# Adding gathered tiles two at a time on TensorE in a graph-network layer (1 core)

## The chip, the cores and the metric

The kernel runs on one core of a Trainium2 chip. The metric is the device time of one launch in microseconds (us). Before the change the median of three runs is 1709.66 us (1708.26 to 1711.62).

The engines have these names in the profile: PE is TensorE's matrix products and PEld its weight loads, DVE is VectorE, ACT is ScalarE, POOL is GpSimd, SP is SyncE, which only issues plain DMAs here.

## The reference

The layer works on 12,500 nodes with 128 features and on 212,500 edges (100,000 in both directions and one loop per node), sorted by their target node.

```python
h = relu(layernorm(x))
msg = relu(h[src] @ W1a.T) @ W1b.T            # one message per edge
sums = segment_sum(msg, dst)                  # 12,500 sums of messages
agg = layer_norm(sums / max(cnt, 1), ln1_g, ln1_b)
fx = layer_norm(h + (h - agg) * w, ln2_g, ln2_b)
out = x + relu(concat([fx, agg]) @ W2a.T) @ W2b.T
```

Since a message depends on its source node alone, the kernel computes `relu(h @ W1a.T)` once per node, adds up these rows per target node, and multiplies the sums by `W1b` afterwards.

## The kernel before

**First stage (to about 103 us).** SP loads `x` in 14 batches. VectorE and ScalarE normalise, TensorE turns and multiplies, and SP writes the rows `relu(h @ W1a.T)` into a table `messages` in the device's memory. The edges' indices are turned into columns and their keys are made.

**Second stage.** The edges lie in 1,661 tiles of 128. They are taken in 36 periods of 46 tiles, and 5 tiles are left at the end. In each period the first 10 tiles are "dense": instead of fetching their messages, TensorE builds 0/1 matrices from the keys (`build`, L637, out of `ones_hot`, which VectorE makes at L1110 and L1111), ScalarE copies them to the tensor `blocks` (L803), and TensorE multiplies them with all messages, which stay on the chip in three bf16 parts (`apply`, L649, 98 products of 385 columns per period). The other 36 tiles are "gathered": GpSimd fetches each tile's 128 rows from the table with an indirect DMA (`gather`, L479) into the tensor `gh`, and TensorE adds it up with one fp32 product of 64 columns (`add_tile`, L625, out of `gh`) whose moving operand, a 0/1 matrix of the targets in a window of 64 nodes, VectorE makes (`ready_hot`, L1118). An fp32 product stands in the trace as two weight loads and two matmuls. Of the 1,301 gathered tiles 71 are not fetched ("raw": the message is computed on the spot, L607, L611, L860), so there are 1,230 gathers.

Six gathered tiles make a chunk (217 chunks, s = 0 to 216, the last with 5 tiles). A chunk starts with a product for its counts (`begin_chunk`, L617), adds its tiles k = 0 to 5 into one PSUM region, and VectorE then adds the region to the sums (`add_chunk`, L1132). There are four buffers for chunks: GpSimd, which works through its gathers in order, waits before chunk s until TensorE has counted `chunk_used` to s - 3, that is, until the last product of chunk s - 4.

**Third stage, interleaved.** As soon as all edges of a tile of 128 nodes are added up, that tile `t` is finished in steps over 16 ticks: turning (L574), the sums (L578, L579), turning again (L583), mixing (L587, L588), turning (L592), the hidden layer (L596, L597), the projection (L601), with statistics on VectorE and copies on ScalarE in between; SP stores the rows and loads those of the next tile. All of these products are fp32.

**What sets the order.** Every engine has its own program, written as a loop over ticks p = 0 to 1317, one gathered tile per tick (`END` = 1301). In a tick TensorE first adds the gathered tile p (s = p // 6, k = p % 6), then does the steps of the node tiles, the raw message, a `build` (10 in every 18 ticks, at L637) and two to five products of `apply`. An engine does its instructions strictly in the order written and waits with semaphores: `add_tile` for the landing of its gather (`got`), `build` for VectorE's matrix and for ScalarE's copy of the one before. In the last period (from tick 1260, where the last dense block has to be ready earlier) `apply` has four or five products in each of the ticks 1262 to 1281; after tick 1283 neither builds nor applies are left.

## Time and profile before

| | |
|---|---|
| median of 3 runs | 1709.66 us |
| the profiled execution's own time | 1713.34 us |
| its span, first to last instruction | 1711.5 us |
| TensorE's mean granted clock | 0.965 |
| busy: PE / PEld / DVE / ACT / POOL | 1471.0 / 1250.8 / 1094.3 / 805.0 / 1259.9 us |

The profile is of one execution. Its span is 1.84 us shorter than its own time. Busy time counts an engine's own instructions; of a gather it is the time in which GpSimd prepares it, not the transfer. The waits say what ended an engine's idle time; "issue" is idle time that nothing in the profile ended. In the timeline neighbouring instructions of one kind are merged with their count; a pair of records whose shown times overlap is one pipelined sequence, so that costs are read from start to start.

### The profile page before, as it was taken

To read this page: it belongs to the slowest core of one execution; us is meant where nothing else is said; L and a number is where in the kernel's file an instruction comes from. 1 tells how busy PE (TensorE), PEld (TensorE's weight loads), DVE (VectorE), ACT (ScalarE), POOL (GpSimd) and SP (SyncE) were. 2 spreads that over 40 slices of the span, in tenths; PEclk is the share of its full clock that TensorE was granted. 3 is DMA by queue.
4 is the path that set the end of the run, shared out by engine and by line. 5 is a ranking of instruction groups with operands and counts; after the bars stand their busy time and mean duration, and the time that the engine had idled before them with its cause. 6 is when DMAs were issued, how large, how long until landed. Compare 5 with 4: busy or idle time off the path is not lost.

```text
span 1711.5 us, 32386 instructions
## 1 busy us (share of the span) xinstructions
PE 1471.0 (86%) x10382; PEld 1250.8 (73%) x10382; DVE 1094.3 (64%) x3755; ACT 805.0 (47%) x1845; POOL 1259.9 (74%) x1310
## 2 busy tenths in 40 slices
PE   4625999899899899899999888989988888999897
PEld 3514888777777777777777777778777777777776
DVE  6796666666666566566666666666666666666654
ACT  4745445444444444444444444444444444444442
POOL 7763777777777777777777777777777777777773
PEclk8956999999999999999999999999999999999996
DMA  8710222222222222222222222222222222222221
GB/s 228 218 42 25 57 60 61 62 61 60 62 62 59 59 62 62 58 63 62 59 63 61 62 60 63 61 60 63 63 61 59 62 62 58 63 63 62 60 59 42
DMA packets 101549, 115.05 MB, mean 67 GB/s; under 512 B 26566, under 2 KB 80570, under 8 KB 101386
## 3 DMA queue, kind: packets, MB, share of 16 engines
q0 software_dynamic: 41632, 85.35, 19.2%
q1 hardware_dynamic: 59754, 27.67, 5.9%
q8 instruction: 85, 1.39, 0.4%
q14 instruction: 78, 0.64, 0.1%
HBM read 100.10 MB, written 12.82 MB: 66 GB/s over the span
## 4 chain that ended last, share of the span: by engine, by line
POOL 66%; issue 21%; DVE 6%; PE 5%; ACT 1%; DMA 0%; DVEq 0%; SPq 0%; ACTq 0%
POOL gh L479 66%; PE ps L537 1%; PE ps L649 1%; DVE blocks L1061 1%; DVE mem L1100 1%; DVE mem L1096 1%; DVE st L1032 0%; PE ps L528 0%; PE ps L625 0%; DMA gh<-in_src_dram 0%; ACT mem L790 0%; PE ps L511 0%; PE ps L587 0%; DMA gh<-messages,idx 0%; PE ps L637 0%
## 5 line engine op out<-in xcount | busy, mean ns | idle before, releaser
L479 POOL DMA_INDIRECT gh<-messages,idx x1230 | 1187.9, 966 | 403.2 <-issue 381.9
L649 PE MATMUL ps<-mem,blocks 128*120 128x385 bf16 x3528 | 781.0, 328 | 0.0
L803 ACT CAST blocks<-ps 128x600 bf16<-128x600 f32 (+1 forms) x720 | 466.7, 648 | 637.5 <-PE ps L637 632.6
L625 PEld LDWEIGHTS ps<-gh 128*128 128x128 f32 x2602 | 435.7, 192 | 151.8 <-DMA gh<-messages,idx 124.1
L625 PE MATMUL ps<-gh 128*128 128x64 f32 x2602 | 466.9, 262 | 58.2 <-DMA gh<-messages,idx 55.8
L649 PEld LDWEIGHTS ps<-mem,blocks 128*120 128x120 bf16 x3528 | 440.2, 134 | 53.7 <-issue 0.2
L637 PE MATMUL ps<-ones_hot 128*128 128x300 bf16 (+1 forms) x1440 | 302.2, 292 | 121.3 <-DVE ones_hot L1111 72.2
L1111 DVE TENSOR_SCALAR ones_hot<-iota_r,key_high 128x600 bf16<-128x600 f16 (+1 forms) x720 | 273.6, 384 | 12.4 <-PE ps L637 12.3
L637 PEld LDWEIGHTS ps<-ones_hot 128*128 128x128 bf16 x1440 | 120.0, 104 | 162.8 <-DVE ones_hot L1111 118.3
L1132 DVE TENSOR_TENSOR nodes<-nodes,ps 128x128 f32 x217 | 62.5, 288 | 205.0 <-PE ps L625 186.3
L1124 DVE TENSOR_REDUCE hot_sum<-gh 128x64 f32<-128x384 f32 (+1 forms) x217 | 172.8, 796 | 1.8 <-issue 0.4
L1118 DVE TENSOR_TENSOR gh<-iota_n,key 128x384 f32<-128x384 f32 (+1 forms) x217 | 119.9, 553 | 1.4 <-issue 1.4
L1176 DVE BATCH_NORM_STATS2 st<-ps 128x6 f32<-128x128 f32 x98 | 29.3, 299 | 140.0 <-PE ps L579 140.0
L1110 DVE TENSOR_SCALAR ones_hot<-iota_l,key_low 128x128 bf16<-128x128 bf16 x360 | 93.5, 260 | 2.3 <-PE ps L637 2.3
L617 PEld LDWEIGHTS ps<-hot_sum,ones 128*128 128x128 f32 x434 | 77.4, 191 | 6.8
L470 POOL DMA_INDIRECT mem<-in_x_dram,idx x61 | 60.0, 983 | 18.6 <-issue 18.6
L617 PE MATMUL ps<-hot_sum,ones 128*128 128x64 f32 x434 | 71.8, 247 | 0.0
L831 ACT ACTIVATE small<-mv,eps 128x1 f32<-128x1 f32 x98 | 29.0, 295 | 66.4 <-DVE mv L1198 66.4
L1196 DVE BATCH_NORM_STATS2 st<-ps 128x6 f32<-128x128 f32 x98 | 29.3, 299 | 44.2 <-PE ps L588 39.1
L1213 DVE TENSOR_TENSOR nodes<-ps,nodes 128x128 f32<-128x128 f32 x96 | 26.0, 271 | 41.0 <-PE ps L601 40.9
L840 ACT ACTIVATE nodes<-ps 128x128 f32<-128x128 f32 x96 | 26.8, 279 | 46.8 <-PE ps L597 46.8
L813 ACT ACTIVATE nodes<-nodes,nm_all,rs_all 128x128 f32<-128x128 f32 x96 | 47.4, 494 | 0.4 <-DMA nodes<-in_x_dram 0.4
(184 smaller groups left out, 1671.0 us busy)
## 6 DMA issues: line engine op xcount, KB each, us to landing
gh<-messages,idx POOLq DMA_INDIRECT x1230, 2.5
nodes<-in_x_dram SPq DMA_DIRECT2D x95, 64.0 KB
out_dram<-nodes SPq DMA_DIRECT2D x95, 64.0 KB
mem<-in_x_dram SPq DMA_DIRECT2D x13, 448.0 KB
messages<-mem SPq DMA_DIRECT2D x12, 448.0 KB
mem<-in_x_dram,idx POOLq DMA_INDIRECT x61
messages<-blocks SPq DMA_DIRECT2D x2, 448.0 KB
gh<-in_src_dram SPq DMA_DIRECT2D x1, 768.0 KB
```

The source lines that it names most:

```text
L470: nc.gpsimd.indirect_dma_start(out=x_src[:, g, :], out_offset=None, in_=x, in_offset=bass.IndirectOffsetOnAxis(ap=index, axis=0)).then_inc ...
L479: return nc.gpsimd.indirect_dma_start(out=gat[:, s % 4, k * D:(k + 1) * D], out_offset=None, in_=table, in_offset=bass.IndirectOffsetOnAxi ...
L617: nc.tensor.matmul(psC[s % 2], ones[:, :], hot_sum[:, s % 4, :], start=True, stop=True)
L625: last = nc.tensor.matmul(psS[s % 2], gat[:, s % 4, k * D:(k + 1) * D], hot[:, s % 4, k, :], start=k == 0, stop=k == n - 1)
L637: last = nc.tensor.matmul(psA[:, i, 0:n], low[:, j, :], R[:, b % 2, i * n:(i + 1) * n], start=True, stop=True)
L649: last = nc.tensor.matmul(psD, A[:, int(h), hi - HIS[h][0], :], parts[:, hi, 0:3 * D + 1], start=hi == 0, stop=hi == NT - 1)
L803: nc.scalar.copy(A[:, h, 0:2 * n, j * DWIN:(j + 1) * DWIN].rearrange("p (b i) c -> p b i c", b=2), psA[:, :, 0:n * DWIN].rearrange("p b (i ...
L1110: nc.vector.tensor_scalar(low[:, j, :], iota_l[:, :], key_low[:, at:at + 1], None, ALU.is_equal)
L1111: nc.vector.tensor_scalar(R[:, b % 2, 0:(hi1 - hi0) * DWIN], iota_r[:, hi0 * DWIN:hi1 * DWIN], key_high[:, at:at + 1], None, ALU.is_equal) ...
L1118: nc.vector.tensor_tensor(hot[:, s % 4, 0:n, :], win.unsqueeze(1).broadcast_to([P, n, WIN]), key[:, a:a + n].unsqueeze(2).broadcast_to([P, ...
L1124: nc.vector.tensor_reduce(hot_sum[:, s % 4, :], hot[:, s % 4, 0:chunk_tiles(s), :].rearrange("p k w -> p w k"), AX.X, ALU.add).then_inc(ho ...
L1132: nc.vector.tensor_tensor(both[:, side, :, ds(at, WIN)], both[:, side, :, ds(at, WIN)], psSC[s % 2], ALU.add).then_inc(sums_set, 1)
```

## The change

In the loop over ticks TensorE no longer adds tile p in tick p. In an odd tick it adds the two tiles p - 1 and p one after the other, in an even one none. Chunks begin at multiples of 6, so the pairs are tiles 0 and 1, 2 and 3, 4 and 5 of a chunk; the counts' product stays in the chunk's first tick. The very last tile (p = `END` - 1 = 1300, k = 4) has no partner and is added alone in its even tick. Nothing else is edited; VectorE, ScalarE, GpSimd and SP keep their instructions and their order.

```diff
                         s, k = p // CH, p % CH
                         if k == 0:
                             begin_chunk(s)
-                        add_tile(s, k)
+                        if k % 2 or p == END - 1:
+                            for i in range(k // 2 * 2, k + 1):
+                                add_tile(s, i)
                     for t, o in nodes_at(p):
```

On TensorE the first chunk stands as follows before (L617 counts, L625 gathered tiles, L637 `build`, L649 `apply`; the number behind x counts products).

```order
L617 MATMUL ps<-hot_sum,ones 128x64
L625 MATMUL ps<-gh 128x64 x2
L637 MATMUL ps<-ones_hot 128x288 x2
L625 MATMUL ps<-gh 128x64
L637 MATMUL ps<-ones_hot 128x288 x2
L649 MATMUL ps<-mem,blocks 120x385 x3
L625 MATMUL ps<-gh 128x64
L649 MATMUL ps<-mem,blocks 120x385 x3
L625 MATMUL ps<-gh 128x64
L637 MATMUL ps<-ones_hot 128x288 x2
L649 MATMUL ps<-mem,blocks 120x385 x3
L625 MATMUL ps<-gh 128x64
```

And now, the same place on TensorE.

```order
L617 MATMUL ps<-hot_sum,ones 128x64
L625 MATMUL ps<-gh 128x64 x2
L637 MATMUL ps<-ones_hot 128x288 x4
L649 MATMUL ps<-mem,blocks 120x385 x3
L625 MATMUL ps<-gh 128x64 x2
L649 MATMUL ps<-mem,blocks 120x385 x3
L637 MATMUL ps<-ones_hot 128x288 x2
L649 MATMUL ps<-mem,blocks 120x385 x3
L625 MATMUL ps<-gh 128x64 x2
```

Tile 2, which stood between two builds, has moved behind the second build and three applies; tiles 2 and 3, and 4 and 5, now follow each other directly.

Near the end of TensorE's program, from tick 1283 on, where only gathered tiles and steps of node tiles are left, this stands before (L592, L574, L596, L597, L601, L578, L579 are steps of node tiles, L658 and L659 place the last dense sums).

```order
L617 MATMUL ps<-hot_sum,ones 128x64
L625 MATMUL ps<-gh 128x64
L592 MATMUL ps<-ident,nodes 128x128
L625 MATMUL ps<-gh 128x64
L574 MATMUL ps<-ident,nodes 128x128
L658 MATMUL ps<-spot,d_sum 128x128
L659 MATMUL ps<-spot,d_sum 128x128
L625 MATMUL ps<-gh 128x64
L596 MATMUL ps<-nodes,w_T 128x128
```

And now, the same place.

```order
L617 MATMUL ps<-hot_sum,ones 128x64
L592 MATMUL ps<-ident,nodes 128x128
L625 MATMUL ps<-gh 128x64 x2
L574 MATMUL ps<-ident,nodes 128x128
L658 MATMUL ps<-spot,d_sum 128x128
L659 MATMUL ps<-spot,d_sum 128x128
L596 MATMUL ps<-nodes,w_T 128x128
```

The tile that stood ahead of L592 has moved behind it, and the tile ahead of L596 has moved to the next tick.

## Rows read from the trace of the kernel before

**Rows 1.** The page, engines (busy us, share, instructions) and the chain that ended last, by engine
```profile
PE 1471.0 (86%) x10382; PEld 1250.8 (73%) x10382; DVE 1094.3 (64%) x3755; ACT 805.0 (47%) x1845; POOL 1259.9 (74%) x1310
POOL 66%; issue 21%; DVE 6%; PE 5%; ACT 1%; DMA 0%; DVEq 0%; SPq 0%; ACTq 0%
```

**Rows 2.** Line L479, the gathers: duration, starts; time to landing
```profile
L479 POOL DMA_INDIRECT gh<-messages,idx x1230: 940/944/2145, 103.5 to 1685.6; - x176
DMA to landing us min/median/max: 2.4/2.5/4.5
```

**Rows 3.** Groups by line, L479 in 1200:1400, 1400:1600, 160:1686: busy us, mean ns
```profile
L479 POOL DMA_INDIRECT gh<-messages,idx x158 | 153.1, 969 | 48.2 <-issue 48.2
...
L479 POOL DMA_INDIRECT gh<-messages,idx x159 | 152.4, 958 | 48.5 <-issue 48.5
...
L479 POOL DMA_INDIRECT gh<-messages,idx x1204 | 1160.5, 964 | 366.9 <-issue 366.6 <-PE ps L625 0.3
```

**Rows 4.** Who waited for whom, POOL: us in total, times, longest us
```profile
POOL gh L479 <- issue: 381.9, 1228, 8.0
POOL gh L479 <- PE ps L625: 21.3, 2, 21.0
```

**Rows 5.** Busy time by stretch, 200:1600: length, then PE, PEld, DVE, ACT, POOL
```profile
200.00:1600.00 1400.00, 1269.77 (x9068) 1079.46 (x9066) 891.71 (x3074) 656.11 (x1527) 1063.88 (x1104) 1.00 0.23 61
```

**Rows 6.** Who waited for whom, TensorE, 200:1600
```profile
PE ps L625 <- DMA gh<-messages,idx: 53.2, 110, 2.1
```

**Rows 7.** Who waited for whom, TensorE, 1645:1672
```profile
PE ps L637 <- DVE ones_hot L1111: 1.0, 1, 1.0
```

**Rows 8.** The timeline of TensorE, the last ticks: start us, us, instruction [idle before]
```profile
1672.94 0.33 PE L592 MATMUL ps<-ident,nodes 128*128 128x128 f32 x1 [0.53 <-DVE nodes L1205]
...
1677.29 0.46 PE L578 MATMUL ps<-w_T,nodes 128*128 128x128 f32 x2 [0.73 <-ACT blocks L818]
...
1679.72 0.77 PE L578 MATMUL ps<-w_T,nodes 128*128 128x128 f32 x2 [0.37 <-ACT blocks L818]
...
1692.59 0.46 PE L578 MATMUL ps<-w_T,nodes 128*128 128x128 f32 x2 [0.18 <-ACT nodes L818]
...
1693.29 0.43 PE L625 MATMUL ps<-gh 128*128 128x64 f32 x2
```

**Rows 9.** The timeline of TensorE, single tiles and pairs, both clocks
```profile
1655.26 0.33 PE L625 MATMUL ps<-gh 128*128 128x64 f32 x2
1655.42 0.28 PE L583 MATMUL ps<-ident,nodes 128*128 128x128 f32 x1
...
1671.41 0.55 PE L625 MATMUL ps<-gh 128*128 128x64 f32 x4
1671.80 0.39 PE L617 MATMUL ps<-hot_sum,ones 128*128 128x64 f32 x2
...
1689.37 0.95 PE L625 MATMUL ps<-gh 128*128 128x64 f32 x4
1690.12 0.74 PE L601 MATMUL ps<-w_T,nodes 128*128 128x128 f32 x2
```

**Rows 10.** The timeline of TensorE, the first chunk
```profile
148.94 0.66 PE L637 MATMUL ps<-ones_hot 128*128 128x288 bf16 x2 [14.05 <-DVE ones_hot L1111]
149.40 0.53 PE L625 MATMUL ps<-gh 128*128 128x64 f32 x2
150.48 0.64 PE L637 MATMUL ps<-ones_hot 128*128 128x288 bf16 x2 [0.56 <-ACT blocks L803]
...
151.88 0.53 PE L625 MATMUL ps<-gh 128*128 128x64 f32 x2
152.20 1.17 PE L649 MATMUL ps<-mem,blocks 128*120 128x385 bf16 x3
```

**Rows 11.** The timeline, one stretched gather
```profile
167.98 0.54 DVE L1118 TENSOR_TENSOR gh<-iota_n,key 128x384 f32<-128x384 f32 x1
168.22 1.12 POOL L479 DMA_INDIRECT gh<-messages,idx  x1 [0.30 <-issue]
```

## The prediction

> **What bounds the kernel now.** I read the chain of waits first. TensorE has the most busy time, 1471.0 us, but the chain that ended last is made of GpSimd to 66%, with 21% of "issue" and only 5% of TensorE [rows 1]. So the page's busiest engine is not the one to follow: the gathers are. Each takes 0.944 us in the median and 0.30 us lie between two (48.2 us for 158), a pitch of 1.25 us, and they run from 103.5 to 1685.6 us [rows 2, 3].
>
> The next question is whether GpSimd ever waits for TensorE, which frees its buffers. It does twice, 21.0 us for the first chunk and 0.3 us once later, 21.3 us in all [rows 4]. After the restart behind that first wait the gathers run at their own pace to the end. A gather lands about 2.5 us after its issue [rows 2], and GpSimd needs a buffer again only four chunks later; a chunk takes some 7.1 us (1,230 gathers in 217 chunks at 1.25 us), so TensorE would have to fall some 15 to 20 us behind before GpSimd notices.
>
> Then TensorE itself: from 200 to 1600 us it is busy 1269.77 of 1400 us [rows 5], so 130 us are idle, 53.2 us of them in front of a gathered tile that had not landed [rows 6]. There it follows the gathers. This ends near 1645 us: from there to 1672 us its only wait is one of 1.0 us for VectorE [rows 7]. The last gather starts at 1685.6 us and lands near 1688.1, but its tile is added at 1693.29 [rows 2, 8]. So two places are not GpSimd's: the first chunk, which holds GpSimd up, and the last 65 us or so, where TensorE and the chain of the last node tiles set the end.
>
> **The change part by part.** No instruction is added or removed on any engine; half of the gathered tiles are added one tick later, and two weight loads that stood apart now stand in one run.
>
> *Price of a joined pair.* A single tile takes 0.16 us from start to start (1655.26 to 1655.42), two in a row 0.39 us (1671.41 to 1671.80) [rows 9]: 0.07 us more than two singles. At the lower clock it is 0.75 us (1689.37 to 1690.12) [rows 9] against twice 0.32 (151.88 to 152.20) [rows 10]: 0.11 us more. Before, a chunk has one run of two fp32 products (counts and tile 0) and five singles: 0.39 + 5 x 0.16 = 1.19 us. Now it has the counts alone and three pairs: 0.16 + 3 x 0.39 = 1.33 us. That is 0.14 us per chunk and 30 us over 217 chunks. From below, a pair could cost nothing more where a node step's fp32 product stood beside the tile already; from above it is these 30 us.
>
> The Trainium skill has the rule behind this on "TensorE: Matmul & The Clock Gate" (Part 2, Step-by-step): TensorE pulls a weight load ahead of the matmul in flight, so that the next weights load while the current matmul runs. It speaks against the change, since a long apply then covers the first load of a single tile, while a short gathered product covers little of the load behind it. The trace agrees with 0.39 us against 0.32. By the rule alone, with TensorE as the bound, all 30 us would be lost; by the waits they are not.
>
> *Where these 30 us are hidden.* From 200 to 1600 us there are about 197 chunks, so 28 us against 130 us of idle time, or against the 53.2 us of waiting for gathers alone [rows 5, 6]. They only make these waits shorter; GpSimd behind them has its three chunks of reserve. I cost this part at nothing. If that cover were gone the price would be the 28 us. Nor does the wait for two tiles cost anything: GpSimd issues in order, so the second tile is the later one, and TensorE waited for it before as well. What is queued behind it is only the odd tick's work; the even tick's work now goes ahead of its tile, and VectorE's `add_chunk`, which waits for tile 5, gets it at the same place.
>
> *The first chunk.* Here GpSimd waits for tile 5 of chunk 0. TensorE starts on a build at 148.94 us, adds tile 2 at 149.40 while it has to wait for ScalarE's copy anyway, and goes on at 150.48 after 0.56 us of idle time [rows 10]. Now tile 2 stands behind that second build: the wait is longer by the tile's 0.32 us, and the tile's 0.32 us are paid later. Two pairs at the lower clock add 2 x 0.11. Together 0.5 us, and all the gathers behind start that much later: +0.5 us on the path. Bounds: 0.2 us (the pairs alone) and 0.8.
>
> *The last period.* From 1645 us on TensorE is full. About 3.5 chunks until the applies end, at 0.14 us: +0.5 us. Bounds 0 and 0.5.
>
> *The last ticks.* After tick 1283 TensorE waits for the node steps, and the gathered tiles fill these waits. Three waits stand where a tile of an even tick stood ahead of them or in their cover: L592 (0.53 us), L578 (0.73 us) and L578 (0.37 us) [rows 8]. The wait then grows by the tile, and the tile comes behind it: 0.16 us at the first and about 0.27 at the others (a tile takes longer after fp32 steps), 0.7 us. In ticks 1298 and 1299 it goes the other way: the turning comes ahead of two tiles, which cover the wait of 0.18 us at L578. I take +0.5 us. Bounds: -0.5 us, if this holds in other even ticks too, and +1.5, if each of some six even ticks loses a tile's time.
>
> *The gathers' own length.* The kernel has a second term here, and it is larger than all of these. Gathers take 964 ns in the mean from 160 to 1686 us, but 944 in the median [rows 2, 3]: 20 ns over 1,204 gathers are 24 us. They are a few long ones, and the timeline shows why: VectorE's 0.54 us comparison for a chunk began at 167.98, the gather at 168.22 us, and the gather took 1.12 us, 0.18 more than the median [rows 11]. So an operation of VectorE that is under way when a gather begins stretches it. VectorE's own order is unchanged, but its operations start on TensorE's signals, which move by tenths of a microsecond against the gathers.
>
> The Trainium skill says on "SBUF — State Buffer" (Who interferes with whom) that GpSimd and VectorE share a pair of ports, which one holds for a whole instruction while the other is blocked, and that an operation of VectorE with two inputs in SBUF contends with one of GpSimd that reads SBUF. The trace agrees with the 0.18 us. The page gives no direction for this change; it says only that who starts first decides.
>
> Bounds from the rows: the stretches of 200 us lie between 958 and 969 ns [rows 3], which for 1,204 gathers at -6 and +5 ns is -7 and +6 us. I take 0, since the mean is over seven such stretches with TensorE at many distances from the gathers, and nothing favours one side.
>
> *The sum.* 0.5 + 0.5 + 0.5 + 0 = +1.5 us. The profiled execution took 1713.34 us (a span of 1711.5 us and 1.84 around it), so 1714.8; it lies 3.7 us above the median of 1709.66 us, and from that median the prediction is 1711.2 us.
>
> **The rivals.** A difference under 0.2%, 3.4 us, can't be told from none here.
>
> *A, the forecast: hidden.* GpSimd's pace stays within -4.9 and +1.9 us of the old one and the ends cost 1.5 us. For it: GpSimd's two waits [rows 4] and TensorE's idle time [rows 5].
>
> *B, slower: more gathers meet a VectorE operation.* The place is the start of each gather, the price about 0.2 us for each further meeting like the one shown [rows 11]. It decides from +1.9 us, some 10 more meetings, on top of the 1.5; that is 1.6 ns in the mean, from 964 to 965.6. At the 969 ns of the worst stretch the time is 1709.66 + 1.5 + 6 = 1717.2 us. For it: a small constant shift repeats in all 36 periods, so the meetings add up instead of averaging out. Against it: the seven stretches differ in both directions.
>
> *C, faster: fewer meetings.* At 958 ns it gives 1709.66 + 1.5 - 7 = 1704.2 us; it decides from -4.9 us, that is from 960 ns. For it: only one stretch is there now. Against it: it has to win back the 1.5 us first.
>
> *D, TensorE is the bound after all.* Then the 30 us of the pairs come on top: about 1740 us. Against it: 53.2 us of waiting for gathers [rows 6] and only 0.3 us of GpSimd's waiting after the start [rows 4]. (The Trainium skill's rule on weight loads, from the page named above, would give this if TensorE set the pace.)
>
> *E, the waits for tiles were the cost.* If TensorE's 53.2 us in front of tiles [rows 6] were on the path, half as many waiting points could give back up to half, 27 us: 1683 us. Against it: the chain has 5% of TensorE [rows 1]; a wait for an engine that is itself late can't be shortened by asking for it less often.
>
> **How the numbers follow.** A 0.58, B 0.25, C 0.13, D 0.02, E 0.02. Faster by over 0.2%: C and E, 0.15; within 0.2%: A, 0.58; slower: B and D, 0.27. The forecast alone runs from 1706.3 to 1713.1. The range reaches into B a little past its worst stretch, to 1718, and into C to near its best, to 1705: outside lie half of C, a quarter of B, D and E, near 2 in 10.
>
> **What would show it.** TensorE's busy time rises by up to 30 us while the span stays. The waits for gathers at L625 become about half as many and shorter in total. GpSimd's chain stays near 66%, with one wait of about 21.5 us for the first chunk and none later. The last gather starts near 1686.1 us plus or minus the change of L479's mean times 1,204, and the last tile is added some 5 to 6 us after its landing. I am wrong if GpSimd waits for TensorE in the middle, if L479's mean leaves 960 to 965.6 ns, or if the tail behind the last gather, 25.9 us now (1685.6 to the end of the span at 1711.5), changes by more than 2 us.

## The result, and the profile after

The changed kernel took 1719.97 us (median of 4 runs, 1715.21 to 1722.24), the kernel before 1710.31 us beside it (4 runs, 1708.26 to 1711.62): ratio 1.005, 95% interval 1.0034 to 1.0066. By the medians it is slower by 9.7 us; 1711.2 was predicted, and the time lies outside the range of 1705 to 1718. This is the direction of rival B; whether it is also B's mechanism is what the experiments ask.

The page of the changed kernel, engines and chain, answers to [rows 1]. (Lines behind 670 are two higher now: L1118 is L1120, L1111 is L1113, L1132 is L1134, L803 is L805.)

```profile
PE 1472.8 (86%) x10382; PEld 1261.8 (74%) x10382; DVE 1093.1 (64%) x3755; ACT 804.2 (47%) x1845; POOL 1262.7 (74%) x1310
POOL 66%; issue 21%; DVE 6%; PE 5%; ACT 1%; DMA 0%; DVEq 0%; SPq 0%; ACTq 0%
```

The chain is the old one. TensorE is busy for 1.8 us more, GpSimd for 2.8 us more. GpSimd's waits, the gathers' line, TensorE's busy time and its waits (both from 200 to 1600 us) answer to [rows 4, 2, 5, 6].

```profile
POOL gh L479 <- issue: 382.3, 1229, 8.0
POOL gh L479 <- PE ps L625: 20.7, 1, 20.7
```
```profile
L479 POOL DMA_INDIRECT gh<-messages,idx x1230: 938/944/2146, 104.7 to 1688.2; - x176
```
```profile
200.00:1600.00 1400.00, 1269.38 (x9064) 1089.71 (x9063) 891.05 (x3073) 654.16 (x1524) 1064.15 (x1103) 0.99 0.23 61
```
```profile
PE ps L637 <- DVE ones_hot L1113: 48.8, 44, 1.7
PE ps L637 <- ACT blocks L805: 41.5, 127, 0.8
PE ps L625 <- DMA gh<-messages,idx: 34.1, 66, 1.9
```

The other two waits of TensorE in the kernel before, in the same stretch:

```profile
PE ps L637 <- DVE ones_hot L1111: 46.1, 47, 1.6
PE ps L637 <- ACT blocks L803: 23.8, 95, 0.7
```

GpSimd waits for TensorE once, for the first chunk, and never again: TensorE is not the bound. TensorE's waits for gathered tiles fell from 53.2 to 34.1 us, and those for ScalarE's copy of a build grew from 23.8 us (95 times) to 41.5 (127 times). That a tile no longer stands between two builds explains this, but was not tested alone. Both are off the path.

What is left is the gathers' length, from 1200 to 1400, from 1400 to 1600 and from 160 to 1690 us (mean ns is the number behind the comma; answers to [rows 3]).

```profile
L479 POOL DMA_INDIRECT gh<-messages,idx x157 | 152.3, 970 | 47.8 <-issue 47.8
...
L479 POOL DMA_INDIRECT gh<-messages,idx x158 | 152.6, 966 | 48.2 <-issue 48.2
...
L479 POOL DMA_INDIRECT gh<-messages,idx x1205 | 1163.0, 965 | 367.2 <-issue 367.2
```

The stretch that had 958 ns before has 966 now, and the mean over the run has 965 in place of 964. That is too little for 9.7 us, and one pair of profiles can't tell more: the profiled execution of after took 1715.21 us, the fastest of its four, that of before 1713.34, above all of its runs. So the measure below is taken over all profiles of the study. I call **stretch** the sum, over the 1,207 gathers behind the first wait, of what each took above 0.944 us; with the mean of a row it is (mean - 944) times the count. The last column counts the gathers held by the comparison L1118, whatever its line number in that kernel. The runs are explained below.

| kernel | ratio to the kernel before, run beside it (95%) | span us | stretch us | of it at L1118 |
|---|---|---|---|---|
| before, in its first profile | 1 | 1711.5 | 23.9 | 12.8 |
| r1_before | 1.0004 (0.9995, 1.0012) | 1708.3 | 20.8 | 12.0 |
| r2_ends | 1.0003 (0.9992, 1.0014) | 1706.3 | 19.5 | 9.8 |
| r2_before_split | 1.0006 (0.9994, 1.0017) | 1706.4 | 17.2 | 9.2 |
| changed kernel, first profile | 1.005 (1.0034, 1.0066) | 1713.4 | 25.5 | 13.7 |
| r1_pairs | 1.0055 (1.0043, 1.0067) | 1713.6 | 28.1 | 16.6 |
| r2_middle | 1.0048 (1.0034, 1.0062) | 1717.2 | 30.7 | 18.8 |
| r2_pairs_split | 1.0063 (1.0049, 1.0077) | 1714.8 | 24.7 | 13.4 |
| r1_before_quiet | 0.9895 (0.9882, 0.9908) | 1687.2 | 1.4 | - |
| r1_pairs_quiet | 0.991 (0.9897, 0.9924) | 1691.8 | 4.9 | - |
| r3_not45 | 1.0016 (1.0007, 1.0026) | 1712.4 | 25.0 | 12.8 |
| r3_only45 | 1.0031 (1.0021, 1.0042) | 1715.2 | 27.0 | 15.9 |
| r3_before_late | 1.0041 (1.0027, 1.0055) | 1714.2 | 30.6 | 19.8 |
| r3_pairs_late | 1.0094 (1.0078, 1.0109) | 1718.8 | 32.5 | 22.2 |
| r4_before_wait | 1.0002 (0.9993, 1.0011) | 1707.2 | 20.2 | 13.3 |
| r4_pairs_wait | 1.0018 (1.0009, 1.0027) | 1708.9 | 20.0 | 9.1 |
| r4_before_first | 1.0083 (1.0069, 1.0096) | 1722.2 | 36.5 | 26.2 |
| r4_pairs_first | 1.009 (1.0077, 1.0104) | 1721.5 | 33.4 | 21.0 |
| r5_before_phase | 0.9966 (0.9953, 0.998) | 1702.5 | 15.4 | 3.2 |
| r5_pairs_phase | 0.9983 (0.9972, 0.9994) | 1708.5 | 17.5 | 7.2 |

Over the twenty profiles the stretch runs from 1.4 to 36.5 us, and span less stretch stays between 1683.6 and 1691.0 us. GpSimd's idle time between these gathers is 367.5 us in every one of them, to 0.1. So the gathers' length is what the kernels differ in. For the change itself, the four profiles with all or nearly all pairs (after, r1_pairs, r2_middle, r2_pairs_split) have a mean span of 1714.8 us and a stretch of 27.3; the four without pairs in the middle (before, r1_before, r2_ends, r2_before_split) 1708.1 and 20.4. The spans differ by 6.6 us and the stretch by 6.9, of which 4.7 are L1118's; the restart behind the first wait is 0.6 us later, the tail behind the last gather 0.9 us shorter. (The medians of all runs differ by more, 9.5 to 9.7 us: the profiled executions of after and r1_pairs were the fastest of theirs.)

### The profile page after: what moved, and what is told of

It reads as the page before. It is cut to its first block, busy times and chain, and to the rows that moved or that the text cites. A ratio compares the mean times of both kernels' runs of the same rounds, so it can differ in the third digit from the quotient of the medians.

```text
span 1713.4 us, 32386 instructions
## 1 busy us (share of the span) xinstructions
PE 1472.8 (86%) x10382; PEld 1261.8 (74%) x10382; DVE 1093.1 (64%) x3755; ACT 804.2 (47%) x1845; POOL 1262.7 (74%) x1310
## 4 chain that ended last, share of the span: by engine, by line
POOL 66%; issue 21%; DVE 6%; PE 5%; ACT 1%; DMA 0%; DVEq 0%; SPq 0%; ACTq 0%
POOL gh L479 66%; PE ps L537 1%; PE ps L649 1%; DVE blocks L1063 1%; DVE mem L1102 1%; DVE mem L1098 1%; PE ps L625 0%; PE ps L528 0%; DVE st L1034 0%; DMA gh<-in_src_dram 0%; ACT mem L792 0%; PE ps L511 0%; PE ps L637 0%; PE ps L587 0%; ACT mem L796 0%
## 5 line engine op out<-in xcount | busy, mean ns | idle before, releaser
L479 POOL DMA_INDIRECT gh<-messages,idx x1230 | 1189.4, 967 | 403.0 <-issue 382.3
L649 PE MATMUL ps<-mem,blocks 128*120 128x385 bf16 x3528 | 774.6, 329 | 0.0
L805 ACT CAST blocks<-ps 128x600 bf16<-128x600 f32 (+1 forms) x720 | 465.6, 647 | 628.4 <-PE ps L637 624.6
L649 PEld LDWEIGHTS ps<-mem,blocks 128*120 128x120 bf16 x3528 | 444.9, 134 | 58.0 <-issue 0.3
L625 PEld LDWEIGHTS ps<-gh 128*128 128x128 f32 x2602 | 384.9, 193 | 72.7 <-DMA gh<-messages,idx 51.8
L637 PE MATMUL ps<-ones_hot 128*128 128x300 bf16 (+1 forms) x1440 | 303.4, 293 | 141.5 <-DVE ones_hot L1113 74.1
L625 PE MATMUL ps<-gh 128*128 128x64 f32 x2602 | 389.4, 266 | 37.0 <-DMA gh<-messages,idx 34.5
L1113 DVE TENSOR_SCALAR ones_hot<-iota_r,key_high 128x600 bf16<-128x600 f16 (+1 forms) x720 | 270.8, 380 | 13.2 <-PE ps L637 13.1
L637 PEld LDWEIGHTS ps<-ones_hot 128*128 128x128 bf16 x1440 | 118.1, 102 | 212.9 <-DVE ones_hot L1113 157.1
L1134 DVE TENSOR_TENSOR nodes<-nodes,ps 128x128 f32 x217 | 62.7, 289 | 214.7 <-PE ps L625 205.1
L1120 DVE TENSOR_TENSOR gh<-iota_n,key 128x384 f32<-128x384 f32 (+1 forms) x217 | 119.8, 552 | 1.4 <-issue 1.4
L1112 DVE TENSOR_SCALAR ones_hot<-iota_l,key_low 128x128 bf16<-128x128 bf16 x360 | 97.6, 271 | 1.5 <-PE ps L637 1.5
L617 PEld LDWEIGHTS ps<-hot_sum,ones 128*128 128x128 f32 x434 | 77.9, 192 | 6.8
L617 PE MATMUL ps<-hot_sum,ones 128*128 128x64 f32 x434 | 72.1, 247 | 0.0
L824 ACT ACTIVATE small<-small 128x1 f32<-128x1 f32 x98 | 19.9, 203 | 62.1 <-DVE small L1187 62.1
```

The source lines that it names most:

```text
L479: return nc.gpsimd.indirect_dma_start(out=gat[:, s % 4, k * D:(k + 1) * D], out_offset=None, in_=table, in_offset=bass.IndirectOffsetOnAxi ...
L617: nc.tensor.matmul(psC[s % 2], ones[:, :], hot_sum[:, s % 4, :], start=True, stop=True)
L625: last = nc.tensor.matmul(psS[s % 2], gat[:, s % 4, k * D:(k + 1) * D], hot[:, s % 4, k, :], start=k == 0, stop=k == n - 1)
L637: last = nc.tensor.matmul(psA[:, i, 0:n], low[:, j, :], R[:, b % 2, i * n:(i + 1) * n], start=True, stop=True)
L649: last = nc.tensor.matmul(psD, A[:, int(h), hi - HIS[h][0], :], parts[:, hi, 0:3 * D + 1], start=hi == 0, stop=hi == NT - 1)
L805: nc.scalar.copy(A[:, h, 0:2 * n, j * DWIN:(j + 1) * DWIN].rearrange("p (b i) c -> p b i c", b=2), psA[:, :, 0:n * DWIN].rearrange("p b (i ...
```

## The experiments

The theories, by the letters that the expectations use. **G**: gathers are stretched by VectorE operations that are under way when they begin, and the pairs shift these operations' phase to the gathers (rival B). **T**: the cost is at the ends (first chunk, last ticks). **P** or **D**: the pairs' price holds TensorE, and through the buffers GpSimd. Within G: **L**, a lock, in which VectorE's work follows TensorE, which follows the landing of a chunk's tile 5, so that L1118 keeps its phase to the gathers; **C**, a cost in proportion to the number of pairs.

### Both kernels again, and without the comparisons

r1_pairs and r1_before are the two kernels unchanged.

> The changed kernel once more. Theory G (gathers stretched): the time above the kernel before, 5 to 10 us in the first runs, is in the mean length of the gathers between the restart behind the first chunk and the last gather; the mean is over 966 ns when the run takes 1719 us or more (each ns is 1.2 us). Theory T (the ends): the mean stays at 964 to 966 ns, the gathers take 1530 to 1532 us, and the first chunk or the time behind the last gather (25.2 us in the first profile) is several us longer. In either case the ratio is 1.003 to 1.007.

> The kernel before against itself: ratio 1.000 within 0.1%, 1709 to 1713 us. It gives a second profile of before: theory G expects a mean gather length of 962 to 965 ns, theory T says nothing of it and expects a time behind the last gather of 25 to 26 us.

Measured 1717.22 us against 1707.68 (1.0055), and 1.0004. The loss stands. In the two quiet kernels the comparisons (L1118 from chunk 4 on, L1110 and L1111 from block 20 on) are replaced by one-column memsets, so that this part of the computation is left out:

```diff
+                if b >= 2 * DN:
+                    nc.vector.memset(R[:, b % 2, 0:1], 0.0).then_inc(r_set, 1)
+                    return
...
+                    nc.vector.memset(hot[:, s % 4, 0, 0:1], 0.0).then_inc(hot_made, 1)
+                    return
```

> The kernel before without nearly all of VectorE's operations that were seen under way when a gather was stretched: from the fifth chunk on the comparison L1118, and from block 20 on L1110 and L1111, are replaced by a one-column memset (stale matrices are used, so this part of the computation is left out). Theory G: the mean gather length falls from 964 to about 948 ns, and the time by 1204 x 16 ns = 19 us, to about 1691 us. Theory T: the gathers may fall as well; it makes no claim on this run alone.

> The changed kernel without the same operations of VectorE. Theory G: the difference to the kernel before without them shrinks to the 1 to 2 us of the ends (0.1%). Theory T: the difference of 5 to 10 us between the two stays, since it has nothing to do with VectorE's operations. Theory P (TensorE holds GpSimd up): the difference stays too, and GpSimd shows waits for L625 behind the first chunk.

Measured 1689.71 (0.9895) and 1693.56 us (0.991). The gathers' group from 160 us on, of r1_before_quiet and of r1_pairs_quiet:

```profile
L479 POOL DMA_INDIRECT gh<-messages,idx x1205 | 1139.0, 945 | 367.2 <-issue 366.6 <-PE ps L625 0.6
```
```profile
L479 POOL DMA_INDIRECT gh<-messages,idx x1204 | 1141.4, 948 | 366.9 <-issue 366.6 <-PE ps L625 0.3
```

The mean falls to 945 and 948 ns. So the comparisons cost the kernel before some 18 us by stretching gathers, and without them the pairs cost 3.9 us in place of 9.5: G holds, and more than half of the loss goes over these operations. The 3.9 us are more than the 1 to 2 expected: r1_pairs_quiet keeps 3.5 us more stretch, and 3.1 of them are at the copy that shifts the sums (L1157 of the kernel before), which met 20 gathers there (4.5 us) and 8 in r1_before_quiet (1.4 us).

Here is a stretched gather in r1_pairs, and the same place three periods later (timeline, VectorE's comparison L1120 and GpSimd's gather; start us, duration us).

```profile
376.52 0.54 DVE L1120 TENSOR_TENSOR gh<-iota_n,key 128x384 f32<-128x384 f32 x1
376.73 1.14 POOL L479 DMA_INDIRECT gh<-messages,idx  x1 [0.30 <-issue]
...
505.08 0.54 DVE L1120 TENSOR_TENSOR gh<-iota_n,key 128x384 f32<-128x384 f32 x1
505.29 1.15 POOL L479 DMA_INDIRECT gh<-messages,idx  x1 [0.30 <-issue]
```

Both times L1120 begins 0.21 us ahead of the gather. The gather then lasts until about 0.82 us behind L1120's end (377.06 to 377.87). That is as if its own 0.944 us began 0.126 us before that end. VectorE's program repeats every period, and the phase often repeats with it: both lines are of the chunk's place s % 6 = 0. In r1_pairs L1120 held gathers in 25 of the 36 chunks of place 1 and in 4 of place 5; in r1_before it was 19 and 24.

### Where in the program

```diff
-                        if k % 2 or p == END - 1:
+                        if CH <= p < TICKS * (NP - 1):
+                            add_tile(s, k)
+                        elif k % 2 or p == END - 1:
```

This is r2_ends (single tiles from tick 6 to 1259); r2_middle has the condition reversed.

> The other part alone: pairs only in the first chunk (ticks 0 to 5) and from tick 1260 on. Theory G: +0 to +2 us on the kernel before; the terms of the prediction for these places sum to +1.5 us. Theory T: +6 to +9 us, all of the loss.

> One part of the change alone: pairs from the second chunk to the end of the last but one period (ticks 6 to 1259), single tiles in the first chunk and in the last period. Theory G (gathers stretched): most of the loss stays, +6 to +9 us on the kernel before, since 35 of 36 periods of gathers meet VectorE as in the changed kernel. Theory T (the ends): no loss, within 2 us of the kernel before.

Measured 1.0003 for the ends and 1.0048 for the middle. T falls: the loss is in the middle. The gathers' group of r2_ends and of r2_middle:

```profile
L479 POOL DMA_INDIRECT gh<-messages,idx x1204 | 1156.1, 960 | 366.9 <-issue 366.6 <-PE ps L625 0.3
```
```profile
L479 POOL DMA_INDIRECT gh<-messages,idx x1205 | 1168.2, 969 | 367.2 <-issue 367.2
```

9 ns over 1,205 gathers are 10.8 us; the spans differ by 10.9. GpSimd never waits for TensorE behind 160 us in r2_middle, so P and D fall too.

### Shorter operations

L1118 in three operations of two tiles each, L1111 in two halves; the same in both kernels.

```diff
-                nc.vector.tensor_tensor(hot[:, s % 4, 0:n, :], ...).then_inc(hot_made, 1)
+                for i in range(0, n, 2):
+                    m = min(2, n - i)
+                    last = nc.vector.tensor_tensor(hot[:, s % 4, i:i + m, :], ...)
+                last.then_inc(hot_made, 1)
```

> The kernel before with the same computation, but VectorE's comparison L1118 (0.55 us) in three operations of two tiles, and L1111 (0.38 us) in two halves, each some 0.21 us. A gather was only seen stretched where an operation began over 0.06 us before it and ended over 0.126 us behind its start, so one of 0.21 us has almost no place to do it. Theory G: the stretch of the gathers falls from 21 to 24 us to under 8 us and the time by 13 to 18 us, to some 1692 to 1696 us. A rival (VectorE pays): VectorE's added operations, some 1,150 at about 0.06 us, delay the builds or the sums so that TensorE falls behind, and the time gains under 5 us.

> The changed kernel with the same split. Theory G: the difference to the split kernel before falls to 0 to 4 us, as with the operations left out (3 us), since what the pairs cost is the meetings. Theory T and theory P (TensorE holds GpSimd up): the difference stays at 8 to 10 us.

Measured 1.0006 and 1.0063: no gain, and my expectation failed for both kernels: their difference, some 9 us, is what T and P had forecast, though T and P fall by r2_ends, r2_middle and GpSimd's waits. Two places in the timeline of r2_before_split:

```profile
385.37 0.68 DVE L1124 TENSOR_TENSOR gh<-iota_n,key 128x128 f32<-128x128 f32 x3
385.51 1.36 POOL L479 DMA_INDIRECT gh<-messages,idx  x1 [0.30 <-issue]
...
493.32 0.68 DVE L1124 TENSOR_TENSOR gh<-iota_n,key 128x128 f32<-128x128 f32 x3
493.39 1.03 POOL L479 DMA_INDIRECT gh<-messages,idx  x1 [0.30 <-issue]
```

Three pieces, without a gap, take 0.68 us where one operation took 0.55. The gather at 385.51 is held to the end of the third piece less 0.126 us (386.05 - 0.126 + 0.944 = 386.87), as if the three were one. The gather at 493.39 is held only as long as the first piece lasts. The second case is the more frequent one: 39 gathers were held to the end of the piece under way (3.0 us in all), 11 to the end of a later one (4.1 us), and I can't say what decides. So the pieces do let gathers in, but the stretch falls only to 17.2 us, with 5.6 us of it at the halves of L1111, and the restart came at 158.3 us in place of 155.8, which takes most of that back. That delay is a part of the rival's price (VectorE pays).

### Which pair

```diff
-                        if k % 2 or p == END - 1:
-                            for i in range(k // 2 * 2, k + 1):
+                        if k > 3:
+                            add_tile(s, k)
+                        elif k % 2:
+                            for i in range(k - 1, k + 1):
```

This is r3_not45, with the pairs (0, 1) and (2, 3) alone; r3_only45 has the pair (4, 5) alone.

> Pairs of tiles 0 and 1, 2 and 3 of each chunk; tiles 4 and 5 alone in their ticks, as before. Theory L (lock): VectorE's order in a chunk hangs on the tile that ends it, tile 5; when TensorE waits for that tile's landing (in 12 to 13% of chunks with singles, 25 to 43% with pairs) VectorE's work is in step with the gathers, and the comparison L1118 then begins within 0.4 us ahead of a gather's start again and again. With tile 5 in a tick of its own the share falls back, L1118 meets 55 to 67 gathers instead of 63 to 85, and the time is within 3 us of the kernel before. Theory C (cost): each joined pair costs TensorE time and pushes everything out of step alike, so two of three pairs keep two thirds of the loss, +5 to +6 us.

> Only tiles 4 and 5 of each chunk as a pair; tiles 0 to 3 in ticks of their own. Theory L: most of the loss, +5 to +9 us, with TensorE waiting at tile 5 in 25% of the chunks or more. Theory C: one third of the loss, about +3 us.

Measured 1.0016 and 1.0031. One pair of three takes more than two by the medians, where C wants twice as much from the two. By C the two pairs would cost two thirds of 0.55%, 1.0037, which lies far outside their interval (1.0007 to 1.0026). C falls. By the traces' records (a tile lands some 2.5 us behind its gather's start) TensorE adds tile 5 within 0.25 us of its landing in 11 to 13% of the chunks 30 to 209 whose tile 5 is fetched in before, r1_before, r2_ends and r3_not45, and in 20 to 43% in after, r1_pairs, r2_middle and r3_only45 (L expected 25% or more of the last, which has 20 to 21%). L1118's stretch by the chunk's place s % 6 goes along: the places 0 to 2 have 5.2 to 5.7 us in the first four and 10.5 to 14.0 in the others; place 5 goes the other way, from 2.4 to 4.8 us down to 0.4 to 1.5. So the pair (4, 5) shifts the phase of each place, and more places lose than win. Two things are left. The two intervals overlap (1.0021 to 1.0026), so how much is due to tile 5 alone isn't settled by these two. And L is not the whole account: in r2_pairs_split the share is only 5%, as in r2_before_split (6%), and yet the pairs cost some 9 us there.

### Work put ahead of L1118

A memset of 240 columns ahead of L1118 in the places 1 and 2 (pairs), two of 150 in the places 1 and 5 (before), to move L1118 by some 0.3 us.

```diff
+                if s % NCH in (1, 2):
+                    nc.vector.memset(spare[:, :], 0.0)
```

> The changed kernel, with a memset of 240 columns of a spare tile (some 0.25 us of VectorE, nothing else reads it) ahead of L1118 in the chunks s % 6 = 1 and 2, whose L1118 began 0.06 to 0.25 us ahead of a gather in 13 to 20 of 30 chunks. Theory L: pushed behind the gather's start they no longer stretch it; L1118's meetings fall by about 25 and the time by 4 to 6 us, to within 2 to 5 us of the kernel before, though VectorE does more. A rival (VectorE's work as such): the added 72 memsets change nothing or cost time.

> The kernel before, with two memsets (some 0.35 us together) ahead of L1118 in the chunks s % 6 = 1 and 5, where L1118 began 0.06 to 0.43 us ahead of a gather in 16 to 22 of 30 chunks. Theory L: meetings of L1118 fall from some 60 to 30 to 40, the stretch by 3 to 6 us, and the kernel is 3 to 6 us (0.2 to 0.35%) faster than before. The rival: no gain.

Measured 1.0094 and 1.0041: slower, against the expectation. The timeline of r3_pairs_late (L1123 is L1118, L480 the gathers):

```profile
306.69 0.26 DVE L1122 MEMSET spare<- 128x240 f32 x1
...
306.76 1.41 POOL L480 DMA_INDIRECT gh<-messages,idx  x1 [0.30 <-issue]
306.87 0.50 DVE L1123 TENSOR_TENSOR gh<-iota_n,key 128x384 f32<-128x384 f32 x1
```

The gather began 0.11 us ahead of L1123, which alone would not stretch it, but behind the memset's start; it lasted until L1123's end less 0.126 us plus 0.944 (1.43 us by that, 1.41 shown). The same holds for all 28 gathers that began in one of these memsets: with a memset directly ahead of L1118 the hold begins with the memset. But a row of operations doesn't simply hold as one, as r3_before_late with its two memsets shows (L1122 is L1118 there):

```profile
425.60 0.35 DVE L1121 MEMSET spare<- 128x150 f32 x2
425.73 0.95 POOL L480 DMA_INDIRECT gh<-messages,idx  x1 [0.30 <-issue]
425.87 0.49 DVE L1122 TENSOR_TENSOR gh<-iota_n,key 128x384 f32<-128x384 f32 x1
```

This gather began in the first memset and kept its 0.95 us, though the second memset and L1122 followed without a gap; five others did the same. Gathers that began in the second, or within 0.01 us ahead of it, were held to L1122's end. Why, and whether a memset holds by itself, no run tells. The edit moved L1118 but lengthened its hold, so it says nothing on L; that more held time makes both kernels slower agrees with G.

### Another place, or another signal, for L1118

First, L1118 ahead of `add_chunk` in the chunk's first tick, so that it doesn't follow tile 5.

```diff
+                        if p % CH == 0 and p // CH + 2 < NS:
+                            ready_hot(p // CH + 2)
                         if p % CH == 0 and 0 < p // CH < NS:
                             add_chunk(p // CH - 1)
...
-                        if p % CH == 1 and p // CH + 2 < NS:
-                            ready_hot(p // CH + 2)
```

> The kernel before with L1118 ahead of add_chunk in the same way. Theory L: TensorE waits for tile 5 less often here, so this place matters less: 0.998 to 1.002 of the kernel before, and the kernel with pairs and the same edit within 4 us of it. Theory C: the kernel with pairs stays 9 us slower than this one.

> Pairs as in the changed kernel, and L1118 stands ahead of add_chunk (L1132) in the chunk's first tick, not behind it in the second. Nothing is computed differently. Theory L (with pairs TensorE more often waits for tile 5's landing; add_chunk then begins in step with the gathers, and L1118, a fixed time behind it in each of the six positions, meets the start of a gather again and again): L1118 no longer hangs on tile 5, its starts spread over the gathers' pitch, about 35% of them (some 65 of 190) meet one as in the kernel before, and the time falls to 1.000 to 1.003 of the kernel before. Without L, if the meetings come with the pairs wherever L1118 stands: the time stays at 1.005. A third outcome: the new place has a lock of its own, and the stretch is far from both (under 6 or over 20 us for L1118); then what decides is the phase and not the pairs as such.

Measured 1722.69 (1.0083) and 1723.3 us (1.009). Both lose 14 to 15 us, the third outcome, and the pairs lose nothing more: 0.6 us lie between the two. The timeline of r4_before_first shows the new place:

```profile
1080.00 0.37 DVE L1111 TENSOR_SCALAR ones_hot<-iota_r,key_high 128x600 bf16<-128x600 f16 x1
1080.16 1.49 POOL L479 DMA_INDIRECT gh<-messages,idx  x1 [0.30 <-issue]
1080.28 0.55 DVE L1118 TENSOR_TENSOR gh<-iota_n,key 128x384 f32<-128x384 f32 x1
...
335.26 0.81 DVE L1124 TENSOR_REDUCE hot_sum<-gh 128x64 f32<-128x384 f32 x1
335.82 0.94 POOL L479 DMA_INDIRECT gh<-messages,idx  x1 [0.31 <-issue]
```

L1118 now often stands directly behind L1111, and this gather, which began 0.12 us ahead of L1118, was held to L1118's end. That is not the rule: of the gathers that began in an L1111 with L1118 directly behind it, 14 were held to L1118's end, all in these two kernels, and 88 only to L1111's (14 of them in these two kernels; all profiles but those of the split and the quiet kernels). What makes the kernels slow is that L1118's stretch is 26.2 and 21.0 us here. The last two rows are of an operation that does not hold: the sum L1124 was under way when the next gather began, and that one took 0.94. The Trainium skill says on "SBUF — State Buffer" (Who interferes with whom) that a `tensor_reduce` never contends with GpSimd on trn2; these rows agree, and over all profiles the 1,950 gathers that began well within L1124 are at most 0.05 us longer than 0.944.

Second, L1118 in its old place, but not before tile 2 of the running chunk has landed. In the traces of r1_before and r1_pairs a tile is added at the earliest 2.43 us behind its gather's start, a little under two pitches of 1.25 us, so a landing comes shortly ahead of a later gather's start.

```diff
                     dve.wait_ge(chunk_used, s - 3)
+                    dve.wait_ge(got[(s - 2) % 4][2], 16 * filled[s - 2, 2])
```

> The kernel before with the same wait ahead of L1118. Theory G: L1118's stretched gathers fall from 61 to 66 (12 to 13 us) to 20 to 30 (4 to 6 us), and the time falls by 6 to 8 us, to 0.995 to 0.997 of the kernel before, so that this one beats both kernels. Rival W: no gain, or a loss. The difference between the two kernels with the wait tells how much of the pairs' loss runs over L1118: by G and the lock at tile 5 (L) it is 2 to 5 us instead of 9.

> Pairs as in the changed kernel, and VectorE does not start the comparison L1118 before tile 2 of the running chunk has landed (its place in VectorE's order stays). Nothing is computed differently. In the traces a tile is added at the earliest 2.46 us after its gather began, which is two pitches of the gathers (2 x 1.247 us): a landing falls on the start of a gather. An L1118 that begins there no longer stands over the start of a gather, and in the trace such a one stretches nothing. In the run of the changed kernel the landing is still ahead of L1118 in about two chunks of three. Theory G (the gathers are stretched by VectorE operations that are under way when they begin): L1118's stretched gathers fall from 77 (16.6 us) to 25 to 40 (5 to 9 us), the restart and the tail stay, and the time falls by 7 to 11 us, from 1.0055 to 0.999 to 1.002 of the kernel before. Rival W (VectorE's new wait, some 1 us per chunk, holds up builds and so TensorE, which then holds up GpSimd): GpSimd waits for TensorE in the middle, and the time does not fall. Rival C (each pair costs in itself): the time stays at 1.005.

Measured 1.0002 and 1.0018: the pairs' loss over before fell from 9.5 to 2.5 us (1.8 us over the kernel before with the same wait), and the kernel before gained nothing, against the expectation. The timeline of r4_pairs_wait shows a comparison that waited, and one that did not have to:

```profile
371.85 0.60 DVE L1121 TENSOR_TENSOR gh<-iota_n,key 128x384 f32<-128x384 f32 x1
371.87 0.94 POOL L479 DMA_INDIRECT gh<-messages,idx  x1 [0.30 <-issue]
...
385.69 0.94 POOL L479 DMA_INDIRECT gh<-messages,idx  x1 [0.30 <-issue]
385.85 0.56 DVE L1121 TENSOR_TENSOR gh<-iota_n,key 128x384 f32<-128x384 f32 x1 [1.67 <-DMA gh<-messages,idx]
```

At 385.85 L1121 begins 0.16 us behind a gather's start and neither suffers. At 371.85 it begins 0.02 us ahead, the gather keeps its 0.94 us, and L1121 takes 0.60 us in place of 0.55. The Trainium skill says on "SBUF — State Buffer" (Who interferes with whom) that whoever issues first gets the shared pair of ports for the whole instruction while the other is blocked. The measurement decides: here the gather, which kept its 0.94 us, delayed L1121 by 0.05 us, not by its own length. Why the kernel before didn't gain: by place, L1118's stretch is 1.4 us in the places 0, 1, 2 and 4 together, and 11.9 in 3 and 5, where tile 2 had most often landed before.

So, third, tile 4's landing for these two places.

```diff
-                    dve.wait_ge(got[(s - 2) % 4][2], 16 * filled[s - 2, 2])
+                    k = 4 if s % NCH in (3, 5) and s > 6 else 2
+                    dve.wait_ge(got[(s - 2) % 4][k], 16 * filled[s - 2, k])
```

> The kernel before with the wait ahead of L1118 chosen by the chunk's place s % 6: for 3 and 5 the landing of tile 4 of the running chunk, for the others that of tile 2 as in r4_before_wait. Nothing is computed differently. There the landing of tile 2 was still ahead of L1118 in half or more of the chunks of the places 0, 1, 2 and 4, and their L1118 stretched the gathers by 1.6 us in all; in the places 3 and 5 it had passed (0% and 22% ahead) and they stretched them by 10.8 us. Tile 4's landing is 1.2 to 1.3 us ahead there. Theory G: the places 3 and 5 fall to some 1 us, L1118 in all to 2 to 5 us, and the time falls by 7 to 10 us, to 0.994 to 0.996 of the kernel before. Rival W (VectorE's wait now costs TensorE, or what follows L1118 falls on the gathers instead): 0.998 or more.

> The kernel with pairs and the same waits. In r4_pairs_wait the places 3 and 5 stretched the gathers by 5.1 and 0.5 us, the others by 1.9. Theory G: L1118 in all at 2 to 5 us, the time at 0.995 to 0.999 of the kernel before. Theory L (the pairs cost only over the phase of what hangs on tile 5): within 4 us of r5_before_phase. Theory C (the pairs cost as such): 9 us above it.

Measured 1704.86 (0.9966) and 1708.35 us (0.9983): both are faster than the kernel before, and r5_before_phase beats both kernels of this case. L1118 stretches 16 gathers (3.2 us) in r5_before_phase where it stretched 66 (12.0 us) in r1_before; the places 3 and 5 went from 11.9 us in r4_before_wait to 0.9. In r5_pairs_phase it keeps 7.2 us, more than the 2 to 5 expected. The gathers' group, VectorE's new wait, and what TensorE still waits for a tile from 200 to 1600 us, in r5_before_phase:

```profile
L479 POOL DMA_INDIRECT gh<-messages,idx x1203 | 1151.1, 957 | 366.6 <-issue 366.3 <-PE ps L625 0.3
```
```profile
DVE gh L1120 <- DMA gh<-messages,idx: 83.8, 86, 2.4
```
```profile
PE ps L625 <- DMA gh<-messages,idx: 4.7, 11, 0.7
```

VectorE now waits 83.8 us for landings, and TensorE hardly waits for a tile any more (4.7 us), so it runs later against the gathers (it waits for VectorE's matrices instead, 104.7 us where it was 46.1); GpSimd behind 160 us still waits for it only once, 0.3 us, as in the kernel before. Its reserve of three chunks covers the delay. The gain is 5.8 us, less than the 7 to 10 expected, since copies of the sums now meet 24 gathers (4.1 us) that met 5 to 8 before. The two kernels lie 3.5 us apart (4 or less by L, 9 by C).

## Why the prediction was wrong, point by point

- *What bounds the kernel*: right. The chain is as forecast, with one wait for the first chunk and no later wait of GpSimd for TensorE. The one wait is 20.7 us, where 21.5 were forecast and 21.0 measured before.
- *The pairs' 30 us hidden*: the cost on the path is nothing, as forecast, but not because waits took the price in. From 200 to 1600 us TensorE is busy 1269.38 us where it was busy 1269.77 [rows 5], so it is also idle as long as before, and no net price of the pairs shows. This is the term's lower bound ("a pair could cost nothing more"), not its 28 us. The waits only changed places: 19.1 us less in front of tiles, 17.7 more for ScalarE's copies, 2.7 more for VectorE's matrices. The forecast left out the last two, and they hurt nothing.
- *First chunk, last period, last ticks* (+1.5 us): neither shown nor contradicted as a sum; the local waits come near the forecast. The first chunk's second build waits 0.87 us where it waited 0.56, the forecast 0.32 more [rows 10], in the timeline of after:

```profile
150.19 0.66 PE L637 MATMUL ps<-ones_hot 128*128 128x288 bf16 x2 [14.06 <-DVE ones_hot L1113]
151.72 0.64 PE L637 MATMUL ps<-ones_hot 128*128 128x288 bf16 x2 [0.87 <-ACT blocks L805]
```

  The three waits of the last ticks grew by 0.22, 0.22 and 0.37 us, forecast 0.16, 0.27 and 0.27 [rows 8]:

```profile
1674.37 0.33 PE L592 MATMUL ps<-ident,nodes 128*128 128x128 f32 x1 [0.75 <-DVE nodes L1207]
...
1678.96 0.46 PE L578 MATMUL ps<-w_T,nodes 128*128 128x128 f32 x2 [0.95 <-ACT blocks L820]
...
1681.45 0.77 PE L578 MATMUL ps<-w_T,nodes 128*128 128x128 f32 x2 [0.74 <-ACT blocks L820]
```

  The ends alone measured +0.03% (r2_ends), 0.5 us with an interval from -1.4 to 2.4 us: 1.5 is inside it, and the tail did not grow (25.9 to 25.2 us). The restart is at 156.7 us where it was at 155.7, but the first gather already started 1.2 us later (104.7 and 103.5 us), in a stage that the change doesn't touch.
- *The gathers' own length*: the step that failed: "I take 0, since the mean is over seven such stretches with TensorE at many distances from the gathers, and nothing favours one side." The term was put at nothing; it measures +6.9 us of stretch over four profiles of each side. The place and the mechanism stood in the prediction, as rival B; the size did not: the timed loss of 9.5 to 9.7 us is larger than the +6 of the term's upper bound and the 1.5 together. Two things in the reasoning were wrong. The seven stretches of 200 us are not independent samples of the phase: the phase of a place often repeats from period to period (0.21 us at 376 and at 505 us; 25 of 36 chunks of one place and 4 of another), so a constant shift moves many periods together, as B said. And the bounds were taken from the spread of one program's own stretches, while a program with other waits or another order can have other phases altogether: the kernels that keep the comparisons span 957 to 974 ns.
- *What would show it*: "L479's mean leaves 960 to 965.6 ns" was too fine a test for one profile; after shows 965, r1_pairs 967.
- *Chances*: B, at 0.25, came true in direction and mechanism. One outcome doesn't tell whether 0.25 was too low. Its argument (a shift that repeats 36 times) was better than that of the zero, but it gives no sign, and C had the same argument on the other side.

What stays open: why the pairs shift the places 0 to 2 into the gathers' starts and not out of them. L's chain over tile 5 agrees with r3_only45 and with the kernels of r4 and r5, where the pairs lose less; it does not account for r2_pairs_split, and the records show no single place where the phase is set. No run explains why the shift was a loss and not a gain. Without L1118 and L1111, or with L1118 on another signal, 0.6 to 3.9 us of the pairs' loss are left (differences of two medians, each known to some 2 us); the 1.5 us of the ends and the copies' stretch are candidates and were not separated. A form of L1118 that holds no gather at all was not tried.

## What to carry to other kernels

When an in-order engine sets the pace and another engine's operations stretch its instructions by standing over their starts, a change that adds no work can cost time by moving phases; in a program that repeats, such a shift need not average out. I could not read its sign from the old trace, so forecast it with a wide range on both sides. Sum the excess over the median duration on the bounding engine first: here it is 20 us of 1,710, as much as GpSimd's one wait for TensorE. A wait for the pacing engine's own event can put such operations where they do less harm: r5_before_phase gained 5.8 us, since the waiting engine had time to spare.

## What the runs showed of the hardware that was not expected

- A gather (an indirect DMA's preparation on GpSimd) is stretched by L1118 if it begins about 0.06 us or more behind L1118's start and more than 0.126 us ahead of its end; it then ends 0.82 us behind L1118's end. In the profiles with L1118 in one piece all 838 such gathers were stretched, 835 of them to within 0.012 us of this. Where no operation of VectorE stood directly ahead of L1118, none of the 300 gathers that began up to 0.2 us ahead of L1118 was; a gather that is first lengthens L1118 by about 0.05 us.
- An operation directly ahead of L1118 can make the hold begin earlier: a memset always did (28 of 28 gathers in r3_pairs_late), L1111 in 14 gathers of some 100, a piece of the split L1118 in 11 of 50. What decides is open.
- Held by: comparisons with two inputs in SBUF (L1118), 16-bit comparisons with a column of scalars (L1111, some 0.1 us each, 46 to 96 gathers in a profile that has them), copies of sums from SBUF to SBUF (L1157). Not held by the sum L1124. Whether a memset holds by itself is open.
